# Attention with 16 heads: a second bank for turned scores, the exponential at their eviction, and the value product a turn later

### What does this kernel compute?

```python
def attention_first(x, w_qkv, b_qkv, w_proj, b_proj):     # 16 heads of 16
    q, k, v = heads(x @ w_qkv + b_qkv)
    scores = jnp.einsum('bqhd,bkhd->bhqk', q, k) * D ** (-0.5)
    attn = jax.nn.softmax(scores, axis=-1)
    return jnp.einsum('bhqk,bhkd->bqhd', attn, v).reshape(B, N, C) @ w_proj + b_proj

def attention_second(x, context, Wq, Wk, Wv, Wo, bo):     # 16 heads of 16
    q, k, v = heads(x @ Wq.T), heads(context @ Wk.T), heads(context @ Wv.T)
    scores = jnp.einsum('bqhd,bkhd->bhqk', q, k) * SCALE
    scores = jnp.where(causal, scores, -inf)
    probs = jax.nn.softmax(scores, axis=-1)
    return jnp.einsum('bhqk,bhkd->bqhd', probs, v).reshape(b, t, c) @ Wo.T + bo

x = layernorm(x + linear_attention(x))
x = layernorm(x + causal_attention_one_head(x, ctx))
x = layernorm(x + mixture_of_depths_block(x))
x = layernorm(x + attention_first(x))
x = layernorm(x + attention_second(x, ctx))
x = layernorm(x + routed_experts(x))                      # 16 experts, 4 a token, and a shared one
```

### What was edited?

In the second round the turned scores of odd groups go to bank 2, from its second turn on; even groups, and all groups of the first round, stay in bank 7. In both rounds the exponential moves: ScalarE takes scores minus the maximum to SBUF with Identity for three groups, VectorE does so for the fourth with its operands exchanged, ScalarE's own pass over the fourth group is gone, and the eviction of the turned scores is an Exp in place of a copy. In the second round the output product is written to the left half of bank 0, where the value product was; the value product is issued behind the first turning of the next iteration; and the router's logits come behind the last turning in place of ahead of it. The counts of semaphores follow.

```diff
@@ -685,6 +685,15 @@
 
         grid = a["grid"]
         f_places = [bank[7], bank[0]]
+
+        def d_turned(n, t, r):
+
+            return bank[2] if n == 1 and t.b and r % 2 else bank[7]
+
+        def d_result(n):
+
+            return bank[2][:, D:2 * D] if n == 0 else bank[0][:, 0:D]
+
         t_bank = [bank[2], bank[7], bank[0], bank[1]]
         ys = a["ys"]
 
@@ -1523,18 +1532,32 @@
 
                 def d_pT_(r, n=n):
                     def stage(t):
-                        wait(pe, d_exp.again(n), t, r + 1)
-                        if r == 0:
+                        if direct(r):
+                            wait(pe, d_exp.again(n), t, r + 1)
+                        else:
+                            wait(pe, d_max.again(n), t, 2 * r + 2)
+                        if n == 0 or t.b == 0:
+                            if r == 0:
+                                wait(pe, d_pTc.again(n), t, NQ, back=1)
+                            else:
+                                wait(pe, d_pTc.again(n), t, r)
+                        elif r >= 2:
+                            wait(pe, d_pTc.again(n), t, r - 1)
+                        elif t.b >= 2:
+                            wait(pe, d_pTc.again(n), t, r + 3, back=1)
+                        elif r == 0:
                             wait(pe, d_pTc.again(n), t, NQ, back=1)
                         else:
-                            wait(pe, d_pTc.again(n), t, r)
+                            wait(pe, d_y.again(0), turn(B - 1), 1)
                         for i in range(QH):
-                            m = pe.transpose(bank[7][:, i * P:(i + 1) * P], d_S[t.p][:, QH * r + i, :], ident)
+                            m = pe.transpose(d_turned(n, t, r)[:, i * P:(i + 1) * P], d_S[t.p][:, QH * r + i, :], ident)
                         m.then_inc(d_pTp.sem, 1)
                     return stage
 
                 def d_pv_(t, n=n):
                     wait(pe, d_bk.again(n), t, 1, back=1)
+                    if n == 1 and t.b:
+                        wait(pe, d_y.again(1), t, 1, back=1)
                     wait(pe, d_vc if n == 0 else e_vc, t, 1)
                     wait(pe, d_pTc.again(n), t, NQ)
                     for g in range(NQ):
@@ -1554,16 +1577,17 @@
                     if n == 0:
                         wait(pe, d_vc, Turn(min(t.b + 2, B - 1), 0, 0), 1)
                     wait(pe, d_y.again(n), t, 1, back=1)
-                    product(bank[2][:, D:2 * D], [d_atT[t.p][:, k, :] for k in range(KC)],
+                    product(d_result(n), [d_atT[t.p][:, k, :] for k in range(KC)],
                             [weight(3)[:, k, :] for k in range(KC)]).then_inc(d_op.sem, 1)
 
 
 
                 last = lambda stage: None if n == 0 else stage
-                rounds.append([(d_pT_(0), 5), (d_proj_, 3), (last(h_fill_(1)), 6), (d_pT_(1), 5),
+                first = lambda stage: stage if n == 0 else None
+                rounds.append([(d_pT_(0), 5), (last(d_pv_), 6), (d_proj_, 3), (last(h_fill_(1)), 6), (d_pT_(1), 5),
                                (d_scores_, 4), (c_scatter_ if n == 0 else None, 0), (e_late_ if n == 0 else None, 0),
                                (last(h_fill_(2, 3)), 7), (last(f_turn_), 7), (d_pT_(2), 5), (d_v_ if n == 0 else None, 3),
-                               (last(f_lg_), 7), (d_pT_(3), 5), (d_out_, 6), (d_turn_, 2), (d_pv_, 5), (last(f_first_pos_), 5),
+                               (d_pT_(3), 5), (last(f_lg_), 7), (d_out_, 6), (d_turn_, 2), (first(d_pv_), 5), (last(f_first_pos_), 5),
                                (last(h_fill_(0)), 5)])
             chained(pe, rounds)
 
@@ -1886,30 +1910,27 @@
                 def d_exp_(r, n=n):
                     def stage(t):
                         wait(act, d_max.again(n), t, 2 * r + 2)
-                        v = d_S[t.p][:, QH * r:QH * (r + 1), :]
-                        if direct(r):
-                            wait(act, d_pTp.again(n), t, NQ, back=2)
-                            for i in range(QH):
-                                at = QH * r + i
-                                m = act.activation(d_S[t.p][:, at, :], bank[3 + r][:, i * P:(i + 1) * P], ACT.Exp,
-                                                   bias=d_mx[t.p][:, at:at + 1], scale=-1.0)
-                            m.then_inc(d_exp.sem, 1)
-                            return
-                        act.activation(v, v, ACT.Exp, scale=-1.0).then_inc(d_exp.sem, 1)
+                        wait(act, d_pTp.again(n), t, NQ, back=2)
+                        for i in range(QH):
+                            at = QH * r + i
+                            m = act.activation(d_S[t.p][:, at, :], bank[3 + r][:, i * P:(i + 1) * P], ACT.Identity,
+                                               bias=d_mx[t.p][:, at:at + 1], scale=-1.0)
+                        m.then_inc(d_exp.sem, 1 if r < DIRECT - 1 else NQ - r)
                     return stage
 
                 def d_pTc_(r, n=n):
                     def stage(t):
                         wait(act, d_pTp.again(n), t, r + 1)
                         wait(act, d_pv.again(n), t, 1, back=2)
-                        act.copy(d_pT[t.p][:, QH * r:QH * (r + 1), :],
-                                 bank[7][:].rearrange("p (a b) -> p a b", a=QH)).then_inc(d_pTc.sem, 1)
+                        act.activation(d_pT[t.p][:, QH * r:QH * (r + 1), :],
+                                       d_turned(n, t, r).rearrange("p (a b) -> p a b", a=QH),
+                                       ACT.Exp).then_inc(d_pTc.sem, 1)
                     return stage
 
                 reader = d_vp.again(n) if n == 0 else d_qkp.again(n)
                 before = b_qp if n == 0 else d_vp.again(1)
                 last = lambda stage: None if n == 0 else stage
-                rounds.append([(last(h_fill_(0)), 6), (d_pTc_(0), 5), (d_exp_(3), 5), (d_qkc_, 3),
+                rounds.append([(last(h_fill_(0)), 6), (d_pTc_(0), 5), (d_qkc_, 3),
                                (d_pTc_(1), 5), (last(h_fill_(1)), 6), (last(h_fill_(2, 3)), 7),
                                (last(f_copy_), 7), (d_pTc_(2), 5), (d_exp_(0), 4),
                                (last(f_logit_), 7), (d_pTc_(3), 5), (d_exp_(1), 4),
@@ -2445,8 +2466,8 @@
                         dve.tensor_reduce(mx, s_, AX.X, ALU.min).then_inc(dm.sem, 1)
                         wait(dve, dm, t, 2 * r + 1)
                         wait(dve, d_pTp.again(n), t, NQ, back=2)
-                        dve.tensor_tensor(d_S[t.p][:, QH * r:QH * (r + 1), :], s_,
-                                          mx.unsqueeze(2).to_broadcast([P, QH, P]), ALU.subtract).then_inc(dm.sem, 1)
+                        dve.tensor_tensor(d_S[t.p][:, QH * r:QH * (r + 1), :], mx.unsqueeze(2).to_broadcast([P, QH, P]), s_,
+                                          ALU.subtract).then_inc(dm.sem, 1)
                     return stage
 
                 def d_div_(t, n=n):
@@ -2467,7 +2488,7 @@
                     wait(dve, d_op.again(n), t, 1)
                     wait(dve, d_xbc.again(n), t, 1)
                     wait(dve, normed.again(round), t, 1, back=2)
-                    dve.tensor_tensor(y[t.p][:], bank[2][:, D:2 * D], d_xb[t.p], ALU.add).then_inc(d_y.sem, 1)
+                    dve.tensor_tensor(y[t.p][:], d_result(n), d_xb[t.p], ALU.add).then_inc(d_y.sem, 1)
                     wait(dve, d_y.again(n), t, 1)
                     ln_stats(round)(t)
```

### What did one profiled run look like?

One profiled execution on the slowest core, in us unless ns is written; L12 is line 12 of the kernel. 1 busy time (PEld: TensorE's weight loads), 2 busy tenths in 40 slices (PEclk: granted clock), 3 DMA queues, 4 the chain that ended last, 5 costly groups with the idle time before them and its releaser, 6 DMA issues.

```text
span 880.3 us, 21341 instructions
## 1 busy us (share of the span) xinstructions
PE 809.8 (92%) x6474; PEld 661.1 (75%) x6475; DVE 543.5 (62%) x1607; ACT 507.0 (58%) x1349; POOL 449.9 (51%) x601
## 2 busy tenths in 40 slices
PE   6989699998998999998999888998999999999995
PEld 3656589876886888876777655555899999999963
DVE  4788648847225888888777899584333333333326
ACT  2466455443517888888888774211555565555524
POOL 4998322200035465544456453777765555555545
PEclk9999999999999999999999999999999999999999
DMA  9610011000029999991511101757475555556546
GB/s 331 213 49 7 13 55 38 24 19 19 25 92 316 290 297 336 282 308 65 203 37 39 38 5 43 278 178 239 121 114 98 92 93 98 88 98 99 91 89 237
DMA packets 86645, 113.52 MB, mean 129 GB/s; under 512 B 8224, under 2 KB 77600, under 8 KB 86048
## 3 DMA queue, kind: packets, MB, share of 16 engines
q1 hardware_dynamic: 71392, 90.49, 33.9%
q0 software_dynamic: 14448, 19.34, 13.2%
q10 hardware_dynamic: 720, 2.63, 0.8%
HBM read 48.40 MB, written 64.05 MB: 128 GB/s over the span
## 4 chain that ended last, share of the span: by engine, by line
PE 57%; DVE 11%; POOL 11%; ACT 8%; issue 8%; DMA 3%; DVEq 0%; SPq 0%; ACTq 0%; POOLq 0%
PE bank L1040 40%; POOL grid L944 7%; PE bank L1532 4%; ACT arena L1894 4%; PE bank L1053 3%; PE bank L1505 3%; PE bank L1542 2%; DMA const<-in_const 1%; ACT arena L1905 1%; PE bank L1400 1%; POOL arena L877 1%; DMA arena<-ys 1%; POOL arena L897 1%; DVE arena L2030 1%; DMA ys<-arena 1%
## 5 line engine op out<-in xcount | busy, mean ns | idle before, releaser
L1040 PE MATMUL bank<-arena 128*128 128x256 f32 (+6 forms) x1028 | 278.3, 405 | 15.2 <-ACT arena L1683 10.3
L1040 PEld LDWEIGHTS bank<-arena 128*128 128x128 f32 (+1 forms) x1028 | 176.3, 191 | 74.0 <-issue 39.3
L1000 POOL DMA_INDIRECT ys<-arena x79 | 123.1, 1558 | 96.4 <-DVE arena L2562 80.1
L1040 PEld LDWEIGHTS bank<-arena,rows 128*128 128x128 f32 x1264 | 155.1, 194 | 8.6 <-ACT arena L1933 3.2
L1040 PE MATMUL bank<-arena,rows 128*128 128x128 f32 x1264 | 157.5, 278 | 2.5 <-ACT arena L1933 2.5
L1894 ACT ACTIVATE arena<-bank,arena 128x128 f32<-128x128 f32 x384 | 114.0, 420 | 5.6 <-DVE arena L2443 5.6
L1943 ACT COPY rows<-arena 128x1024 f32 x79 | 82.6, 1045 | 32.8 <-issue 23.9
L2551 DVE TENSOR_TENSOR arena<-arena,bank 128x256 f32<-128x256 f32 x79 | 33.4, 422 | 106.6 <-ACT arena L1928 106.1
L1905 ACT COPY arena<-bank 128x512 f32<-128x512 f32 x128 | 79.8, 624 | 21.0 <-PE bank L1532 20.1
L1532 PE MATMUL bank<-const,arena 128*128 128x128 f32 x512 | 80.5, 280 | 12.4 <-ACT arena L1905 9.6
L858 POOL TENSOR_TENSOR lr<-mv,const 128x1 f32<-128x1 f32 x48 | 9.1, 190 | 161.4 <-DVE mv L1980 161.3
(11 more groups left out here) (294 smaller groups left out, 1441.6 us busy)
## 6 DMA issues: line engine op xcount, KB each, us to landing
grid<-arena SPq DMA_DIRECT2D x1, 37264.0 KB, 134.0
arena<-in_f_w SPq DMA_DIRECT2D x18, 768.0 KB, 6.4
arena<-grid SPq DMA_DIRECT2D x79, 137.0 KB, 2.6
arena<-ys SPq DMA_DIRECT2D x8, 512.0 KB, 7.7
inT<-in_ctxT SPq DMA_DIRECT2D x30, 128.0 KB, 2.0
X<-in_x SPq DMA_DIRECT2D x1, 2048.0 KB
arena<-in_c_w SPq DMA_DIRECT2D x2, 1024.0 KB, 5.1
ys<-arena SPq DMA_DIRECT2D x1, 2048.0 KB, 10.3
```

The source lines that it names most:

```text
L1000: pool.indirect_dma_start(ys, bass.IndirectOffsetOnAxis(ap=number, axis=0), s_y[t.ring(YR)], None, compute_op=ALU.add).then_inc(l_sy[t.rin ...
L1040: m = pe.matmul(o, lhs[k], rhs[k], start=k == 0, stop=k == n - 1)
```

### How long did it take before?

| what | value |
|---|---|
| time before, median of 3 | 880.6 us (879.74 to 883.43) |
| profiled execution: its own time | 882.08 us |
| profiled execution: span | 880.3 us |
| TensorE matmuls busy | 809.8 us, 92% |
| VectorE busy | 543.5 us, 62% |
| ScalarE busy | 507.0 us, 58% |
| GpSimd busy | 449.9 us, 51% |

### What happened to the run time?

New time over old: 0.9929, so faster.

The changed kernel takes 875.73 us (median of 5, 873.79 to 876.38) against 881.67 us for the kernel before on the same chip: 0.9929 times, 95% interval 0.9911 to 0.9946. Run again later beside another experiment it took 876.64 against 880.57 us, 0.995 times, interval 0.9931 to 0.997. So it is 4 to 6 us faster.

The account below looks back on a forecast made before the run. TensorE was taken to set the turns of about 8 us in both attentions. Removing the second attention's wait for the single bank gave 880.6 - 5.4 = 875.2 us, stated as 875, other terms about zero; range 869 to 880.5 us.

Parts of the forecast that it names:

- The mechanism: Second attention: TensorE sets the turn and waits on the single bank for turned scores; two banks remove that wait.
- the main term: Second attention: the wait for the eviction goes with two banks, 0.34 us a turn, 5.4 us in all.
- 16 turns: Second attention: the 0.34 us gain was counted for each of 16 turns, 5.4 us.
- what was left of the page's wait for evictions: 4.2 of 9.6 us, put mostly to the first attention, which keeps one bank, and counted as staying.
- The exponential's move: Both attentions: ScalarE loses a pass, 7.2 us in ten turns, buying nothing directly; activations and evictions keep their times.
- The wait for the residual addition: Second attention, output product's bank: VectorE should finish the addition during the next turn's first turned scores; about zero.
- the forecast's slower case: Later value product delays VectorE's division, TensorE waits 0.4 us a turn for the addition, 6 us lost: 885 us; slower 0.08.

### Why was the prediction right, and where its terms were not?

The forecast was 875 us from 880.6, in a range of 869 to 880.5; measured were 875.7 against 881.7 us, and 876.6 against 880.6 the second time. The mechanism was right and the main term near its size; that the total came within 1 us is in part luck, as the last paragraph of this section shows.

**The main cause is the second bank for turned scores together with the order that makes it usable.** In the kernel before, a turning group couldn't start until ScalarE had emptied the one bank. Two banks and the new order alone, with the exponential left where it was, took a turn of the second attention from 8.03 to 7.41 us and the kernel to 0.9947 and 0.9958 times (two runs). The exponential at the eviction alone left the turn at 8.04 us and the kernel at 1.0016 times. TensorE sets the pace there, busy 19.11 of 20 us before and 19.77 after, as forecast. The new order with one bank wasn't run; but the third and fourth groups now run back to back, and with one bank the fourth would have to wait for the eviction of the third, some 0.6 us.

**The main term was mis-sized twice, and the errors nearly cancelled.** The forecast took 0.34 us a turn, the idle time before the turning matmuls that was put down to the eviction, times 16 turns: 5.4 us. Measured were 0.61 us in each of seven turns in the middle, 1.5 us in the three turns ahead of them together and nothing in the last five, 5.8 us in all over fifteen turns. The row of idle time before the matmuls (4.6 us in ten turns) is too low a reading of such a wait, because part of it is recorded as busy time, the ends of matmuls being modelled: in one turn TensorE's busy time fell from 7.66 to 7.33 us for the same matmuls, and its idle time from 0.37 to 0.08; the row of their weight loads (9.6 us idle in ten turns, 2.1 us in the 10.75 turns after) is too high: 7.6 of the 9.6 us are put down to issue, in which the engine waited for nothing that the profile shows. The distance from start to start in the timeline is right: 0.28 us less ahead of the second group, 0.27 us less around the third and fourth.

The Trainium skill, page "Perfetto Trace Analysis", section "Identifying the Most-Contended Engine", says that the busy share of matmuls is no good measure of how close TensorE is to its limit, and takes the arithmetic done and the busy share of the weight loads in its place. The trace agrees on the first, by the 0.33 us above; for the price of one wait neither engine's row of idle time gave the number.

**"16 turns" was wrong.** In turns 11 to 15 VectorE does the routing of the first eight sequences beside the attention, and those turns take 8.3 to 9.9 us before and after. With that routing put in one place they took 7.70 us once, 7.42 three times and 6.82 once. The forecast read ten turns in the middle and multiplied. It also put down to the first attention most of what was left of the page's wait for evictions, 4.2 of 9.6 us; the trace has 1.6 us there and 6.9 us in the second attention.

**The exponential's move was given no cost, and it cost 0.8 us once.** The load of ScalarE's table, 1.28 us, comes ahead of the first exponential. That used to be an instruction ahead of the first turning; now it is the eviction on which TensorE waits. The first turn of the first attention is 8.00 or 8.01 us in every kernel with the exponential at the eviction, and 7.19 or 7.20 us in every one without.

**The wait for the residual addition was called about zero; that held in the loop and not at its end.** With the value product put back in its old place the wait cost 0.16 us a turn and 5 us once in the last turn, where VectorE does the addition only behind its routing, and the whole gain was gone (881.5 us against 882.4). That is close to the route on which the forecast's slower case would have come true. In the order chosen no turn shows the wait, but the last value product begins 12.1 us behind the last maximum in place of 6.4 us.

**Not in the sum: the drain.** Behind the last turn VectorE's routing is the limit: TensorE can't go on before 7.8 us behind the last maximum, in the kernel before as in the changed one. Before, TensorE made the last value product inside that wait; now the product comes behind it. In the first profile this made TensorE 1.2 us late, at full clock, and the stretch from the last maximum to the experts' loop went from 83.70 us to 85.01. In the second profile the granted clock behind the wait was 0.61 over 8 us besides, eight products took 6.26 us in place of 3.70, and the stretch took 87.38 us. So 1.3 to 3.7 us of the 5.8 came back: about 1.2 us by the new order in both, and most of the rest of the larger figure by the clock. This is read from the timelines; no run tried it by itself.

**Open.** The experts' loop, which the change doesn't touch, took 226.3 to 227.2 us in all six profiles with two banks and 229.0 and 229.5 us in the two with one. The two longer ones have a stretch of half clock near 640 us that the six lack, behind a longer wait for slot transfers (1.8 and 2.5 us against 0.8 to 1.2). Why wasn't tried. That the total landed within 1 us of the forecast is partly luck by this: of the 6.4 us between the two profiles, the parts that the change touches gave 3.5 us net, and the rest came from parts that it doesn't touch. In the first pair of profiles the second attention won 5.8 us, the first attention and the drain lost 1.0 and 1.3 us, and the untouched loop and tail gave 2.7 and 0.7 us, the untouched start taking 0.5 us.

### What carries over to other kernels?

When an engine waits on one buffer that another one empties, read the price from start to start of a whole turn, and then look at each turn of the loop: those in which another engine is the limit give nothing. Look also at what a stage that moves one place later stands behind when the loop ends: here it left a wait that used to hide it. A second bank is worth it if what must move out of the bank doesn't pick up a wait elsewhere; here the product that shares a bank with its successor had to go one place later, or all was lost. Before a function is moved from one ScalarE instruction to another, look where its table load lands.

### What did the runs show of the hardware?

TensorE's clock can take back part of what TensorE saved, but not each time. With TensorE waiting 13.34 us for VectorE the granted clock was 0.50 over 10 us, and eight matmuls (128x512) that take 3.70 us at full clock took 5.72 us. In one profile of the changed kernel, with 4.12 of 8 us busy and a wait of 2.83 us, it was 0.61 over the next 8 us; in the other, with a wait of 2.39 us, it was 1.00 over the next 8 us, as it was before the change with 5.83 of 8 us busy. The kernel with the exponential's move alone, where TensorE had waited 0.89 us at most since the last maximum, had the lower level (0.50) from 536.9 to 540.2 us, and its drain was no longer than before (83.45 us). An Exp eviction of 128x512 took 635 ns, a copy of the same bank 624 ns, and Identity and Exp over 128x128 took 418 and 420 ns. A load of ScalarE's table took 1.28 us, with no further gap on either side.
